# Squares of the queries: from GpSimd to ScalarE and VectorE in an adaLN block with gated retention

## The diff under test

ScalarE squares the queries straight from the two PSUM banks, in one operation ahead of its copy of them. VectorE adds the two halves in a new stage, `query_sums`, which stands in the list behind the splits, the keys and the head constants, ahead of the gate copies. GpSimd's stage `queries` is gone, so that its first operation in this stretch is the gate product. Waits on the squares by the decayed queries become waits on `qT`.

```diff
-    order += both("keys") + [("head_constants", 0), ("gate_copies", 1),
+    order += both("keys") + [("head_constants", 0), ("query_sums", 0), ("query_sums", 1), ("gate_copies", 1),
...
-            def queries(e):     # GpSimd
-
-                pool.wait_ge(qT_ready[e], 1)
-                for half in range(HALVES):
-                    g.tensor_tensor(q_sq[e][:, half], qT[e][:, half], qT[e][:, half],
-                                    ALU.mult).then_inc(qsq_ready[e], 1)
-                pool.wait_ge(qsq_ready[e], 2)
-                pool.wait_ge(split_step[e], 2)
-                g.tensor_tensor(q_sum[e], q_sq[e][:, 0], q_sq[e][:, 1], ALU.add).then_inc(qsq_ready[e], 1)
...
             def query_decays(e):     # GpSimd; the same on VectorE
-                pool.wait_ge(qsq_ready[e], 2)
+                pool.wait_ge(qT_ready[e], 1)
...
             def queries(e):     # ScalarE
                 act.wait_ge(projected[e], 2)
+                act.wait_ge(zT_ready[e], 1)
+                a.activation(q_sq[e], banks(e, 0), ACT.Square).then_inc(sq_ready[e], 1)
                 a.activation(qT[e], banks(e, 0), ACT.Copy).then_inc(qT_ready[e], 1)
...
             def query_eps(e):     # ScalarE; the same in key_scale on VectorE
-                act.wait_ge(qsq_ready[e], 3)
+                act.wait_ge(qsq_ready[e], 1)
...
+            def query_sums(e):     # VectorE
+                dve.wait_ge(sq_ready[e], 1)
+                dve.wait_ge(split_step[e], 2)
+                v.tensor_tensor(q_sum[e], q_sq[e][:, 0], q_sq[e][:, 1], ALU.add).then_inc(qsq_ready[e], 1)
```

More of the change, by code:

```diff
@@ L287, in adaln_block @@
         q_placed = sem("q_placed")
+        sq_ready = sems("query_squares")
         qsq_ready = sems("qsq_ready")
@@ L638, in ffn_out @@
                         add_residual(g, e, tiles)
-            walk(dict(queries=queries, raw_gates=raw_gates, gated_outputs=gated_outputs, split_weights=split_weights,
+            walk(dict(raw_gates=raw_gates, gated_outputs=gated_outputs, split_weights=split_weights,
                       query_decays=query_decays, silu_gate=silu_gate,
@@ L1328, in key_scale @@
                 dve.wait_ge(ktok_ready[e], 3)
-                dve.wait_ge(qsq_ready[e], 3)
+                dve.wait_ge(qsq_ready[e], 1)
                 for rows, out_rows, parity in ((slice(0, P), slice(0, P), 0), (pair_rows(0, 0), pair_rows(0, 1), 1),
@@ L1342, in query_decays @@
                 dve.wait_ge(q_placed, 16 * HPH)
-                dve.wait_ge(qsq_ready[e], 2)
+                dve.wait_ge(qT_ready[e], 1)
                 v.tensor_tensor(q_dec[e][0], qT[e][:, 0], decay_T[e][:, 0], ALU.mult).then_inc(qdec_ready[e], 1)
@@ L1469, in _ @@
                       second_modulation=second_modulation, raw_gates=raw_gates, gate_copies=gate_copies,
-                      logit_weights=logit_weights, arg_constants=arg_constants, head_constants=head_constants,
+                      query_sums=query_sums, logit_weights=logit_weights, arg_constants=arg_constants, head_constants=head_constants,
                       decay_parts=decay_parts,
```

## The computation

```python
h = layernorm(x) * (1 + ca) + sa            # x: (16, 512, 256)
q = rmsnorm(h @ Wq); k = rmsnorm(h @ Wk); v = rmsnorm(h @ Wv); g = h @ Wg
gt = log_sigmoid(h @ Wgt) / 16              # log decay, 16 heads of 16 channels
# per head and chunk of 64 tokens: bc = cumsum(gt)
# o = (q k^T * exp(bc_i - bc_j), causal) v + (q exp(bc)) S;  S is carried over the chunks
x = x + ga * ((silu(g) * rmsnorm(o)) @ Wo)
h = layernorm(x) * (1 + cb) + sb
x = x + gb * (sigmoid(xr @ Wr.T) * (relu(xk @ Wk.T) ** 2 @ Wv.T))   # xr, xk: token shifts of h
```

## The kernel as it stood

| | before |
|---|---|
| time, median of 3 runs | 158.26 us (157.8 to 158.29) |
| span of the profiled execution, slowest core | 156.1 us (cores: 153.7 to 156.1) |
| TensorE busy | 122.0 us (78%) |
| VectorE busy | 127.1 us (81%) |
| ScalarE busy | 76.3 us (49%) |
| GpSimd busy | 61.2 us (39%) |
| mean granted TensorE clock, die 0 / die 1 | 0.940 / 0.901 |

### Profiler output for the unedited kernel

The page is one execution under the profiler, slowest core; times in us unless marked ns, Lnnn a source line. Parts: engine busy times, 40 slices in busy tenths (PEclk is TensorE's granted clock), DMA queues, the critical chain, the costliest instruction groups (busy, mean ns, idle before and its releaser), DMA issues.

```text
span 156.1 us, 3751 instructions; the slowest of 8 cores (153.7 to 156.1 us)
## 1 busy us (share of the span) xinstructions
PE 122.0 (78%) x1239; PEld 85.7 (55%) x1239; DVE 127.1 (81%) x229; ACT 76.3 (49%) x161; POOL 61.2 (39%) x69
## 2 busy tenths in 40 slices
PE   1873398999995059890865999969989995999990
PEld 0260355886794057650643656645657752756990
DVE  5579988999999998899997588991645999799363
ACT  5310047944452034768169598982744143646500
POOL 5699866129995000297500009914000012020060
PEclk9975559999999556999699999999999999998888
DMA  2899981088440059000000111200036000000015
GB/s 64 228 272 323 259 289 51 4 274 263 64 72 0 17 176 301 8 4 0 0 0 0 35 42 21 50 9 4 0 94 179 0 0 0 0 4 4 0 67 202
DMA packets 11411, 13.21 MB, mean 85 GB/s; under 512 B 1952, under 2 KB 8192, under 8 KB 11392
## 3 DMA queue, kind: packets, MB, share of 16 engines
q1 hardware_dynamic: 11392, 12.97, 29.1%
HBM read 5.79 MB, written 1.05 MB: 44 GB/s over the span
## 4 chain that ended last, share of the span: by engine, by line
PE 46%; DVE 23%; issue 19%; ACT 6%; DMA 3%; DVEq 1%; SPq 0%; ACTq 0%
PE ps L1093 8%; PE ps L1040 7%; PE ps L865 6%; PE ps L1132 5%; DVE x_buf L1210 4%; DMA x_buf<-in_L_attn_x 3%; PE ps L1060 3%; PE ps L1104 2%; PE ps L1083 2%; PE ps L974 2%; DVE v_pairs L381 2%; PE ps L1024 2%; DVE kv_scale_log L1319 2%; DVE ln_stats L1201 2%; ACT x_buf L780 2%
## 5 line engine op out<-in xcount | busy, mean ns | idle before, releaser
L1040 PE MATMUL ps<-q_diag,k_buf 128*64 128x256 f32 x128 | 17.6, 401 | 0.0
L1392 DVE TENSOR_TENSOR x_buf<-ps,x_buf 128x512 f32<-128x512 f32 x16 | 10.9, 689 | 5.5 <-ACT x_buf L780 2.7
L852 PE MATMUL ps<-chunk_keep 128*128 128x512 bf16 x35 | 12.3, 512 | 3.5 <-DVE chunk_keep L1169 3.5
L780 ACT ACTIVATE x_buf<-ps,kv_scale_log 128x256 f32<-128x256 f32 x32 | 12.6, 477 | 4.3 <-PE ps L1024 4.3
L626 POOL TENSOR_TENSOR late<-late 128x512 f32<-128x512 f32 x4 | 5.5, 1391 | 20.7 <-ACT late L769 20.7
L392 POOL TENSOR_TENSOR q_diag<-k_buf 128x512 f32<-128x512 f32 x2 | 2.7, 1327 | 27.7 <-ACT k_buf L807 27.7
L582 POOL TENSOR_TENSOR x_buf<-late 128x512 f32<-128x512 f32 x4 | 9.9, 2504 | 6.3 <-ACT late L691 6.3
L1210 DVE TENSOR_SCALAR x_buf<-x_buf,ln_mv,rstd 128x256 f32<-128x256 f32 x8 | 11.3, 1468 | 0.8 <-ACT rstd L665 0.8
L1060 PE MATMUL ps<-x_buf,v_pairs 128*32 128x64 f32 x256 | 8.1, 224 | 4.2 <-DVE x_buf L1392 2.5
L1040 PEld LDWEIGHTS ps<-q_diag,k_buf 128*64 128x64 f32 x128 | 8.2, 142 | 4.1 <-issue 0.4
L1060 PEld LDWEIGHTS ps<-x_buf,v_pairs 128*32 128x32 f32 x256 | 5.3, 109 | 8.8 <-issue 8.8
(11 more groups left out here) (192 smaller groups left out, 359.7 us busy)
## 6 DMA issues: line engine op xcount, KB each, us to landing
q_diag<-chunk_decay SPq DMA_DIRECT2D x1, 2048.0 KB, 8.7
state_diags<-chunk_decay SPq DMA_DIRECT2D x1, 1792.0 KB, 8.3
x_buf<-in_L_attn_x SPq DMA_DIRECT2D x2, 512.0 KB, 7.1
state_diags<-in_L_wmod SPq DMA_DIRECT2D x2, 512.0 KB, 8.4
v_pairs<-chunk_decay SPq DMA_DIRECT2D x1, 1024.0 KB, 8.8
state_diags<-in_L_attn_x SPq DMA_DIRECT2D x2, 512.0 KB, 5.1
out<-k_buf SPq DMA_DIRECT2D x3, 256.0 KB, 2.3
state_diags<-in_L_wmod SPq DMA_DIRECT2D x2, 256.0 KB, 7.6
```

The costliest lines, as they stand in the source:

```text
L780: a.activation(probs[e][:, u % 2, cols], bank(e, 2)[:, cols], ACT.Exp, scale=1.0 / GATE_NORM, bias=kv_scale_log[e][:, c, t:t + 1]).then_in ...
L852: mm(dst, chunk_keep[:, 0:P], chunk_keep[:], start=True, stop=True)
L1040: last = mm(pair_scores(e, 0, c, parity), kT[e][:, half, cols], q_diag[e][:, parity::2, cols], start=True, stop=True)
L1392: v.tensor_tensor(part, bank(e, 0), part, ALU.mult).then_inc(probs_ready[e], 1)
```

## A guess before measuring

VectorE was taken to set the pace, with TensorE waiting on its value copies. Splits save 9.6 - 4.9 - 1.0 = 3.7 us, additions cost 1.3 us, net 2.4 us: forecast 155.9 us, range 154.6 to 157.1.

## Measured

Change in run time: -2.6%.

The kernel after takes 154.41 us (153.63 to 155.95, 4 runs) against 158.11 us for the kernel before on the same chip (now 4 runs, of which the first three had the median 158.26): a ratio of 0.9735, 95% interval 0.9687 to 0.9782, or 4.2 us less. Measured again on another chip the ratio was 0.9802, interval 0.9767 to 0.9837, or 3.1 us less. The two intervals share 0.9767 to 0.9782, which is 3.4 to 3.7 us. The medians of the table differ by 3.7 us only: the ratio leaves out one execution of the kernel after, at 155.95 us, in which one die ran slower than the other.

The account below looks back on a forecast made before the run.

Parts of the forecast that it names:

- the free prices: VectorE's splits: with GpSimd quiet, a subtraction costs about 0.65 us and a cast 0.38 us.
- The gate product that stays: GpSimd's gate product, ready near 41.8 us, should still hold up one VectorE split by about 1 us.
- The saving on the splits: VectorE's ten split operations: 9.6 us before, 4.9 us free, 1.0 us still held up, so 3.7 us saved.
- The additions on the path: VectorE takes on two additions of the subtractions' width on the same path, costing 1.3 us.
- what follows the value copies: Value copies, key stages and the zeroing transfer behind the split's placement were to move forward with the saving.
- the start of the sum: On VectorE the saving was counted over the ten split operations only, from 41.75 to 51.36 us, 9.6 us.
- The clock: TensorE's gap shrinks from 6.31 to about 4 us, still ending at the lower clock; otherwise up to 1.5 us more gain.
- ScalarE's squares: ScalarE has idle time around the queries, so its two squares should cost the path nothing.

## Looking back

### Why the prediction was right in its direction and too small in its size

I had said that VectorE sets the pace where the change acts, that GpSimd's squares hold up its splits (the ten operations that cut the decay sums into three bf16 parts), that taking them away saves 3.7 us and that the two additions, now VectorE's, cost 1.3 us, and so forecast 155.9 us, 154.6 at the least. It was 154.41 us, a gain of 4.2 us by its ratio (3.1 us on a second chip) where I had 2.4.

**The main cause** is that GpSimd and VectorE hold each other up while both work in SBUF. A split of the decay sums takes 0.38 us (cast) or 0.65 us (subtraction) beside a quiet GpSimd and about 1.45 us beside a busy one. With GpSimd's squares gone VectorE reaches the value copies, on which TensorE waits, 3.47 us sooner, and that lead is still there 27 us later (3.5 us by the medians of the cores). With six GpSimd multiplications added back that nobody waited for, the gain was lost altogether: the ratio to the kernel before was 1.0053 (1.0033 to 1.0073). With the original squares and additions left on GpSimd but run beside the value copies, which VectorE reads from PSUM, the ratio was 0.9686 (0.9647 to 0.9726), at least the gain of the change.

The Trainium skill's page "SBUF — State Buffer", section "SBUF: two separate sides", says that the two engines share one pair of ports as an exclusive lock, which a VectorE operation needs in a two-port mode or, against a GpSimd operation that reads SBUF, with two SBUF inputs, and that the loser waits for the whole instruction. The two runs agree with the lock: the held-up operations on SBUF grew by about 1 us, copies out of PSUM by nothing (7.22 us for sixteen in either case). In one place the trace shows more than one instruction's wait: in the kernel before, GpSimd's first square lasted 5.35 us, through several VectorE operations, where a free one takes 1.02 us.

**Right:** the free prices, 0.76 / 2 and 1.30 / 2 us in the trace after. The gate product that stays and holds up one split: two subtractions take 2.27 us, not 1.30. The saving on the splits, 3.9 us measured for 3.7. The additions on the path: with them left out the value copies started 1.34 us sooner and the ratio was 0.9697 (0.9657 to 0.9738). And that what follows the value copies moves forward with them.

**The step that failed** is the start of the sum. I began it at the first split, at 41.75 us, though GpSimd had been squaring from 34.27 us, and took the scans and the clamp before it as if they were free of it. They were not: the two scans went from 3.13 to 2.33 us and the clamp from 0.61 to 0.42, and VectorE reached the first split 0.94 us sooner. The sign was there to be read: GpSimd's first two squares took 7.27 us, two later ones 2.67. Seen alone, the second scan before lasts 1.99 us from 38.72 on, and after 1.20 us. With this term the sum is 0.94 + 3.9 - 1.3 = 3.5 us, inside the intervals of both measured gains (3.4 to 4.9 us and 2.6 to 3.7 us). What the 4.2 us of the first chip have beyond it was not traced to a cause and is no more than the noise allows.

**The clock** I had priced at up to 1.5 us more if the shorter gap kept it high, without a row for that figure. In the kernel before it is worth nothing in this place; in the kernel after it was not tested. With the gap of the kernel before filled with matmuls, the granted clock stayed at 1.00 and the gate projection ended 1.3 to 2.8 us sooner, but the ratio was 1.0031 (1.0008 to 1.0055). VectorE's next operation on what hangs on that projection ended at 67.2 to 67.3 us on all cores of the kernel before, whether it began at 65.95 or, behind a slower TensorE, at 67.11 us: GpSimd's weight products were in the way until then.

**ScalarE's squares** I had called free. They nearly are: they make ScalarE's next operation for VectorE, the magnitudes of the gates, start 0.16 us later behind TensorE's raw gates (0.26 us after them, where it was 0.10). What did cost something is a link that I had left out. On one core of the second chip TensorE ran the query projections at the low clock, its raw gates ended at 40.83 us instead of 37.68, and VectorE waited 1.82 us for their magnitudes; that core was the slowest of its run. In the kernel before, VectorE's slow scans hid such lateness: raw gates that ended at 39.06 us delayed nothing. So the quicker VectorE is, the more it feels TensorE's clock here. Whether this makes the two chips differ was not tested, and their intervals overlap.

### What to carry to other kernels

Where GpSimd and VectorE work at the same time, price each GpSimd operation by the VectorE operations on SBUF that it overlaps, about 1 us for each short one here, and begin that sum where GpSimd starts, not where the slow rows catch the eye. Before moving such work to another engine, look for a stretch in which VectorE reads PSUM: the same operations moved there cost nothing, and spared the 1.3 us of additions as well. And a low clock behind a gap is worth filling only if the matmuls behind it are what the next wait ends on.

### What the runs showed of the hardware

A held-up VectorE operation is lengthened by about as much when it is tiny. Four-element operations of a later stage, in the kernel before, first with GpSimd quiet (four of them) and then beside its weight products:

```profile
61.38 0.75 DVE L1319 TENSOR_SCALAR kv_scale_log<-kv_log 64x4 f32<-64x4 f32 x4
...
67.28 3.77 DVE L1319 TENSOR_SCALAR kv_scale_log<-kv_log 64x4 f32<-64x4 f32 x4
```

That is 0.19 us each against 0.94 on average and 1.20 for the last one, while GpSimd's weight products beside them take 1.27 us each. A share of bandwidth would not lengthen four elements by five times what they need; a wait for a turn does.

The hold-up goes both ways. The first of GpSimd's squares before lasted 5.35 us, from 34.27 us until VectorE was in its second scan, while beside the value copies a square took 1.02 us. An operation that reads PSUM is spared: VectorE's sign of the gates, one input in PSUM, took 0.66 us beside GpSimd's second square in the kernel before and 0.67 us with GpSimd idle in the kernel after.
